# Twenty-four narrow row loads after the scores, and three steps of the first layer put elsewhere in its block

## The chip, the cores and the metric

The kernel runs on one core of one Trainium2 chip. The metric is the device time of one execution in microseconds (us). TensorE (PE) multiplies matrices, VectorE (DVE) and ScalarE (ACT) work on tiles, GpSimd (POOL) does a few small powers, and SyncE (SP) issues nearly all DMAs in one queue.

## The reference, cut to what matters

The program takes 8 sequences of 512 tokens with 128 features through two layers. The change touches only the first, and there both halves of it:

```python
# first layer, attention: 16 heads of width 8, causal
q = x @ W_q ; lat = layernorm(x @ W_dkv) ; k = lat @ W_uk ; v = lat @ W_uv
scores = einsum(rope(q), rope(k)) / sqrt(8)      # 512 x 512 for each head
out = softmax(where(causal, scores, -inf)) @ v @ W_o
# first layer, experts: 32 experts of width 64 and a shared one of width 128,
# 4 of 32 chosen for each token (groups of 8 first, then experts), on the same normed input
h = silu(x @ gate_w) * (x @ up_w) * routing_weight ; out += h @ down_w
# second layer: a gated delta rule with a short convolution, and two more expert blocks
```

## The kernel before, in words

Each layer is a loop of 8 blocks, one for a sequence; all blocks of the first layer run before all blocks of the second. `schedule_l0` writes out by hand the order of the steps of one block of the first layer. PE, ACT and DVE each walk through that list and run the steps that they have a part in; SP has a list of its own. Engines wait for each other by counting semaphores alone. A name such as `v_x1` or `p_score` is a semaphore that the engine of its first letter raises (`p_` PE, `a_` ACT, `v_` DVE, `g_` POOL), `d_` one that a DMA raises.

One block has two parts.

*Expert part.* For `p` from 0 to 16 (16 pairs of experts, then the shared one) `gu p` multiplies the normed input by a gate and an up matrix into banks 1 and 3 or 5 (L579, L582), ACT takes the silu of the gate (L1031), `hid p` on DVE multiplies it by the up product and by the routing weights (L1433, L1436), and `wbd p` multiplies by the down matrix into bank 7 (L591). The gate matrix of `p` waits for the silu of `p - 1`, since both use bank 1. Between these steps stand 64 `max` steps, four to each `p` from 1 to 16: PE computes one tile of 128 query rows of scores (L607), DVE takes its row maximum (L1444). PE may be two tiles ahead of DVE. After 32 maxima and after 64 the maxima are turned and written through DRAM into the query rows (`maxneg`, `maxrows`).

*Score part.* 48 `exp` steps: PE computes the scores again with the maximum already subtracted (L629, L634), ACT takes their exponential (L1040). After each 12 of them `pv` multiplies by the values (L647). The rest of the block follows: `nd` (L658), a reciprocal (L1466), `attn_out` (L665), and the sum that ends the block in the tile x1 (L1472).

The *front* of the next block (fnorm, fT, fq, flat, flatT, fk, fv, froute, fw) is a chain that makes the normed input and its transpose, q, k, v and the routing weights. In the loop it stands between the `exp` steps, with `fnorm` at the end of the expert part.

To keep precision with bf16 inputs, q and k are each split in three bf16 planes, and a score is the sum of the six products of planes whose numbers add up to at most 2. So each head has 48 contraction rows: 6 kinds of 8 rows. The tiles QS and KS hold them: 48 partitions at 0 for the even heads, 48 at 64 for the odd ones. DVE writes planes (`qs3`, `ks3`), SP copies them to DRAM and back. Before the change DRAM holds all six kinds of each row next to each other (L358, L363), so that one DMA fetches 48 partitions by 4 head pairs: 192 KB. Eight such loads make up a block's rows (L394). The first four, for heads 0 to 7, are issued once the planes are in DRAM and the score part has passed its middle; the last four once all 48 scores are computed. The `max` steps 0 and 32 wait for one half each (L604).

`gu 0` of the next block runs on PE ahead of `attn_out` (L557, L558). Its silu is the first instruction of ACT's loop body (L1017), ahead of the copy of x (L1019), which waits for x1, and of the copy of v out of its bank (L1022).

Of the kernel before, what the change touches and what calls it, by code (L numbers as in the profile page):

```python
# [16 lines left out]
P = 128  # L17
# [17 lines left out]
KINDS = 6  # L35
KROWS = KINDS * HD
# [30 lines left out]
    v_qs3 v_ks3 d_scrq d_scrk d_q0 d_k0 d_q1 d_k1 p_gate0 p_up0 v_w0 p_w0T v_wt v_flink p_v""".split()  # L67
# [27 lines left out]
def schedule_l0():  # L95


    order, n = [], 0
    for p in range(1, PR0 + 1):
        many = 4  # L100
# [16 lines left out]
    order += [("pv", NQ - 1), ("nd",), ("gu", 0), ("attn_out",)]  # L117
# [62 lines left out]
def build(nc, x_in, w_last, out, weights, scratch, per, sizes):  # L180
# [5 lines left out]
    with ExitStack() as ctx:  # L186
# [54 lines left out]
        for n in FIRST:  # L241
# [64 lines left out]
            v_lvar g_lrstd a_lexp v_lsfc v_w0 p_w0T v_wt v_qs3 v_ks3 d_scrq d_scrk d_q0 d_k0 d_q1 d_k1  # L306
            p_gate0 p_up0 p_gate p_up a_sg v_t v_hid p_down p_max v_max v_nm p_mT v_nmt v_nm3 d_scrm d_m d_m2
# [42 lines left out]
        def _(sp_):  # L350
# [33 lines left out]
            def scratch_in(half, b, k):  # L384
                if k and half:
                    sp_.wait_ge(*s["p_score"].at(b, 12 * NQ))
                pairs = slice(NP // 2 * half, NP // 2 * half + NP // 2)
                for name, scr, dst in (("q", scrq, QS), ("k", scrk, KS)):
                    if half == 0:
                        sp_.wait_ge(*s["d_scr" + name].at(b, 48, k))  # L390
# [1578 lines left out]
```

## Time and profile before

| What | Before |
|---|---|
| device time, median of 3 runs (lowest to highest) | 2824.74 us (2820.24 to 2826.4) |
| the profiled execution: device time | 2826.4 us |
| its span in the trace | 2824.6 us |
| first layer, 8 blocks, first `gu 1` to the end | 70.2 to 1056 us |
| PE busy | 2475.9 us, 88% of the span |
| DVE busy | 2023.5 us, 72% |
| ACT busy | 1136.4 us, 40% |
| DMA traffic | 152.01 MB, mean 54 GB/s |

The page splits the span into 40 slices; the first fifteen are the first layer. A timeline row gives start, length, engine, line and operation, and in square brackets the idle time ahead of it with its releaser. PEclk is the granted clock of TensorE as a share of 2.4 GHz.

### The profile page before, as it was taken

How to read it: one execution, taken by the hardware profiler on the slowest of the kernel's cores; microseconds unless marked ns; L12 is line 12 of the kernel's file. 1: busy time of each engine (PE TensorE's matmuls, PEld its weight loads, DVE VectorE, ACT ScalarE, POOL GpSimd, SP SyncE). 2: the span in 40 equal slices, each digit the busy share in tenths (PEclk: the TensorE clock that was granted, in tenths of full speed). 3: DMA queues.
4: the chain of work that ended last, by engine and by line, in shares of the span. 5: the costliest groups of instructions: out<-in, count | busy, mean ns of one | idle time of the engine just before them, and what ended most of it. 6: DMA issues, size and time to landing. Idle time of an engine off the chain costs nothing.

```text
span 2824.6 us, 48661 instructions
## 1 busy us (share of the span) xinstructions
PE 2475.9 (88%) x15408; PEld 1617.0 (57%) x15408; DVE 2023.5 (72%) x6329; ACT 1136.4 (40%) x2066; POOL 311.4 (11%) x236
## 2 busy tenths in 40 slices
PE   2989889898988978898898899899799899799898
PEld 1434344343444435685585586586586586586586
DVE  3858677586776758769668668768767867866966
ACT  0132232313223135445446446446446445435534
POOL 1000000000000002012012022021110210210211
PEclk9979989898898987899899899899999999899889
DMA  4231312223031222102101201201201101111110
GB/s 154 77 92 34 98 44 75 55 60 94 31 102 43 72 59 71 45 20 64 46 18 49 65 9 56 66 2 60 67 3 61 46 24 61 39 31 39 60 31 31
DMA packets 158271, 152.01 MB, mean 54 GB/s; under 512 B 81128, under 2 KB 122672, under 8 KB 157520
## 3 DMA queue, kind: packets, MB, share of 16 engines
q1 hardware_dynamic: 155024, 142.83, 17.8%
q10 hardware_dynamic: 3008, 6.36, 0.6%
q8 instruction: 105, 1.72, 0.3%
q14 instruction: 134, 1.10, 0.1%
HBM read 121.29 MB, written 27.85 MB: 53 GB/s over the span
## 4 chain that ended last, share of the span: by engine, by line
PE 56%; DVE 24%; issue 13%; DMA 2%; ACT 2%; SPq 1%; POOL 1%; DVEq 0%; ACTq 0%; POOLq 0%
PE bank L909 5%; PE bank L919 5%; PE bank L591 4%; PE bank L579 4%; PE bank L501 4%; PE bank L582 4%; DVE arena L1658 3%; PE bank L607 3%; DVE arena L1656 3%; DVE arena L1600 3%; PE bank L647 3%; DVE arena L1612 2%; PE bank L896 2%; PE bank L878 2%; PE bank L869 2%
## 5 line engine op out<-in xcount | busy, mean ns | idle before, releaser
L919 PEld LDWEIGHTS bank<-wring,arena 128*128 128x128 f32 x2048 | 279.9, 201 | 134.2 <-issue 127.4
L909 PE MATMUL bank<-arena,wring 128*128 128x512 f32 x512 | 299.4, 671 | 57.1 <-ACT arena L1161 57.1
L1161 ACT ACTIVATE arena<-bank,w_b 128x512 f32<-128x512 f32 x256 | 175.0, 687 | 376.4 <-PE bank L909 376.1
L919 PE MATMUL bank<-wring,arena 128*128 128x128 f32 x2048 | 284.1, 286 | 18.0 <-DVE arena L1771 15.8
L1600 DVE SCALAR_TENSOR_TENSOR arena<-bank,w_convw,arena 128x511 f32<-128x511 f32 (+2 forms) x384 | 254.8, 736 | 24.1 <-ACT arena L1071 24.1
L1444 DVE CUSTOM_DVE_ANT_0 bank<-bank,arena 128x128 f32<-128x128 f32 (+3 forms) x512 | 249.1, 492 | 0.0
L1040 ACT ACTIVATE arena<-bank 128x512 f32<-128x512 f32 (+1 forms) x384 | 172.7, 535 | 188.9 <-PE bank L634 187.3
L1031 ACT ACTIVATE arena<-bank 128x512 f32<-128x512 f32 x128 | 76.4, 597 | 395.8 <-PE bank L579 395.8
L501 PE MATMUL bank<-w_ident,arena 128*128 128x128 f32 (+2 forms) x652 | 126.5, 326 | 91.3 <-DVE arena L1340 51.3
L591 PE MATMUL bank<-arena 128*128 128x128 f32 x1088 | 157.6, 288 | 2.7 <-DVE arena L1429 2.7
L501 PEld LDWEIGHTS bank<-w_ident,arena 128*128 128x128 f32 (+2 forms) x652 | 82.8, 147 | 120.2 <-issue 47.6
L579 PE MATMUL bank<-arena 128*128 128x512 f32 x256 | 148.0, 661 | 0.0
L591 PEld LDWEIGHTS bank<-arena 128*128 128x128 f32 x1088 | 131.7, 191 | 21.0 <-issue 9.8
L909 PEld LDWEIGHTS bank<-arena,wring 128*128 128x128 f32 x512 | 87.0, 205 | 97.0 <-ACT arena L1161 70.3
L582 PE MATMUL bank<-arena 128*128 128x512 f32 x256 | 135.3, 610 | 8.2 <-ACT arena L1022 8.2
L1258 POOL TENSOR_TENSOR junk<-arena 128x512 f32<-128x512 f32 x64 | 65.2, 1039 | 700.4 <-DVE arena L1732 423.2
L724 PE MATMUL bank<-arena,w_Wqkvz 128*128 128x512 f32 x256 | 136.4, 659 | 0.0
L325 DVE TENSOR_TENSOR tick<-nhalf 128x1 f32<-128x1 f32 x600 | 94.0, 157 | 48.6 <-PE bank L607 41.9
L607 PE MATMUL bank<-arena 48*128 48x128 bf16 (+3 forms) x512 | 109.6, 307 | 15.5 <-DVE arena L1455 10.0
L1244 POOL TENSOR_TENSOR arena<-arena 128x512 f32<-128x512 f32 x64 | 92.3, 1474 | 276.4 <-ACT arena L1090 245.1
L607 PEld LDWEIGHTS bank<-arena 48*128 48x128 bf16 x512 | 36.3, 93 | 146.9 <-issue 70.5
L1773 DVE SCALAR_TENSOR_TENSOR arena<-bank,arena 128x128 f32<-128x128 f32 x224 | 63.1, 344 | 67.0 <-PE bank L919 49.5
(284 smaller groups left out, 4806.1 us busy)
## 6 DMA issues: line engine op xcount, KB each, us to landing
wring<-in_w_last SPq DMA_DIRECT2D x66, 512.0 KB, 3.8
arena<-scrw SPq DMA_DIRECT2D x260, 128.0 KB, 3.0
arena<-scrg SPq DMA_DIRECT2D x32, 512.0 KB, 5.5
arena<-scrq SPq DMA_DIRECT2D x36, 192.0 KB, 3.9
arena<-scrk SPq DMA_DIRECT2D x36, 192.0 KB, 4.6
scrn<-arena SPq DMA_DIRECT2D x64, 64.0 KB, 1.9
arena<-scrn SPq DMA_DIRECT2D x8, 512.0 KB, 3.7
scrx<-arena SPq DMA_DIRECT2D x8, 512.0 KB, 3.3
```

The lines of the kernel that those rows point to most:

```text
L501: return nc.tensor.transpose(dst, src, W["ident"][0:k, 0:k])
L579: mm(bk[:, :], W["gate0"][:, p, :] if p < PR0 else W["sg"][:], xnT, start=True, stop=True).then_inc(*s["p_gate"].up)
L582: mm(bk[:, :], W["up0"][:, p, :] if p < PR0 else W["su"][:], xnT, start=True, stop=True).then_inc(*s["p_up"].up)
L591: last = mm(bank[7][:, t * P:(t + 1) * P], HID[:, p % 2, t * P:(t + 1) * P], W["down0"][:, p, :] if p < PR0 else W["sd"][:], start=(p == 0 ...
L607: mm(bk[:, 0:w], QS[o:o + KROWS, h // 2, qt * P:(qt + 1) * P], KS[o:o + KROWS, h // 2, 0:w], start=True, stop=True, tile_position=(o, 0)). ...
L724: mm(bk[:, :], W["Wqkvz"][:, m * P:(m + 1) * P], zT, start=True, stop=True).then_inc(*s["p_qkv"].up)
L909: mm(bank[HBANK[f]][:, :], wring[:, e % 2, k * P:(k + 1) * P], xn1T, start=True, stop=True).then_inc(*s["p_fh"].up)
L919: last = mm(bank[OBANK[e]][:, t * P:(t + 1) * P], GH[:, f % 2, t * P:(t + 1) * P], wring[:, e % 2, FC * P + k * D:FC * P + (k + 1) * D], s ...
L1040: fn(PT[:, slot, col:col + w], bank[SBANK[n % 4]][:, 0:w], ACT.Exp, scale=float(HD) ** -0.5).then_inc(*s["a_p"].up)
L1161: fn(GH[:, f % 2, :], bank[HBANK[f]][:, :], ACT.Gelu_apprx_tanh, bias=W["b1"][:, f:f + 1]).then_inc(*s["a_gh"].up)
L1444: v.tensor_tensor_reduce(bk[:, 0:w], bk[:, 0:w], W["maskq"][:, S - w:S], 1.0, PAD, ALU.add, ALU.max, mx[:, col:col + 1]).then_inc(*s["v_ma ...
L1600: ins = v.scalar_tensor_tensor(out=cv[:, k:S], in0=bank[2 + m % 4][:, 0:S - k], scalar=W["convw"][:, m, 3 - k:4 - k], in1=cv[:, k:S], op0= ...
```

## The change

Four things change. (1) DRAM holds three planes of q and k instead of six kinds; QS and KS are filled by 24 loads of 8 partitions by 8 head pairs (64 KB each), all issued after the last score, and behind the first weights; `max 0` waits for all 24. (2) `gu 0` moves from ahead of `attn_out` to the head of the list, and its silu on ACT behind the two copies. (3) The maxima are dealt out anew: none at `p = 1`, six at `p = 2` and `p = 3`, four from then on. (4) `fnorm` moves from the end of the expert part to the end of `p = 10`; fT and fq stand ahead of the first `exp`, and the rest of the front moves up between the `exp` steps.

```diff
-KINDS = 6
-KROWS = KINDS * HD
+QSPLIT = (0, 0, 1, 0, 2, 1)
+KSPLIT = (0, 1, 0, 2, 0, 1)
+KROWS = 6 * HD
...
-    order, n = [], 0
+    order, n = [("gu", 0)], 0
     for p in range(1, PR0 + 1):
-        many = 4
+        many = 0 if p == 1 else 6 if p in (2, 3) else 4
...
+        if p == 10:
+            order.append(("fnorm",))
-    order += [("maxneg", 1), ("hid", PR0), ("wbd", PR0 - 1), ("maxrows", 1), ("wbd", PR0), ("fnorm",)]
-    ahead = {(0, 2): [("fT",)], (0, 4): [("fq",)], (0, 8): [("flat",)], (1, 2): [("flatT",)], (1, 6): [("fk",)],
-             (1, 10): [("fv",)], (1, 11): [("froute",)], (2, 6): [("fw",)]}
+    order += [("maxneg", 1), ("hid", PR0), ("wbd", PR0 - 1), ("maxrows", 1), ("wbd", PR0), ("fT",), ("fq",)]
+    ahead = {(0, 2): [("flat",)], (0, 9): [("flatT",)], (1, 1): [("fk",)], (1, 6): [("fv",)], (1, 7): [("froute",)],
+             (2, 3): [("fw",)]}
...
-    order += [("pv", NQ - 1), ("nd",), ("gu", 0), ("attn_out",)]
+    order += [("pv", NQ - 1), ("nd",), ("attn_out",)]
...
             def scratch_out(b, k):
+                planes = lambda scr, lo, hi: scr[lo:hi].rearrange("s p n -> p s n")
                 sp_.wait_ge(*s["v_qs3"].at(b, 1, k))
-                for t, planes in ((0, 3), (3, 2), (5, 1)):
-                    sp_.dma_start(scrq[:, t:t + planes, :], qs3[:, 0:planes, :]).then_inc(*s["d_scrq"].up16)
+                sp_.dma_start(planes(scrq, 0, 3), qs3).then_inc(*s["d_scrq"].up16)
                 sp_.wait_ge(*s["v_ks3"].at(b, 1, k))
-                for t, plane, times in ((0, 0, 3), (3, 1, 2), (5, 2, 1)):
-                    if k and plane == 2:
-                        sp_.wait_ge(*s["p_score"].at(b, 6 * NQ))
-                    sp_.dma_start(scrk[:, t:t + times, :], ks3[:, plane:plane + 1, :].broadcast_to((P, times, S))
-                                  ).then_inc(*s["d_scrk"].up16)
+                sp_.dma_start(planes(scrk, 0, 2), ks3[:, 0:2, :]).then_inc(*s["d_scrk"].up16)
+                sp_.wait_ge(*s["d_scrq"].at(b, 16, k))
+                sp_.dma_start(planes(scrk, 2, 3), ks3[:, 2:3, :]).then_inc(*s["d_scrk"].up16)
...
-            def scratch_in(half, b, k):
-                if k and half:
+            def scratch_in(b, k):
+                if k:
                     sp_.wait_ge(*s["p_score"].at(b, 12 * NQ))
...
+                for name, scr, dst, kinds in (("q", scrq, QS, QSPLIT), ("k", scrk, KS, KSPLIT)):
+                    if name == "k":
+                        sp_.wait_ge(*s["d_scrk"].at(b, 32, k))
                     for hh in range(2):
-                        part = bass.AP(tensor=scr.tensor, offset=(2 * pairs.start + hh) * KROWS * S,
-                                       ap=[[S, KROWS], [2 * KROWS * S, NP // 2], [1, S]])
-                        sp_.dma_start(dst[64 * hh:64 * hh + KROWS, pairs, :], part
-                                      ).then_inc(*s[f"d_{name}{half}"].up16)
+                        for t, kind in enumerate(kinds):
+                            rows = 64 * hh + HD * t
+                            part = bass.AP(tensor=scr.tensor, offset=kind * P * S + hh * HD * S,
+                                           ap=[[S, HD], [2 * HD * S, NP], [1, S]])
+                            sp_.dma_start(dst[rows:rows + HD, :, :], part).then_inc(*s["d_" + name].up16)
...
-            ahead_of_loop(scratch_out, first_rows, first_weights, last_rows)
+            ahead_of_loop(scratch_out, first_weights, scratch_in)
...
             with act.Fori(0, LOOPS) as b:
-                act.wait_ge(*s["p_o"].at(b, 0))
-                act.wait_ge(*s["p_gate0"].at(b, 1))
-                fn(SG[:, 0, :], bank[1][:, :], ACT.Silu).then_inc(*s["a_sg"].up)
                 act.wait_ge(*s["v_x1"].at(b, 0))
```

ACT's queue at the head of its loop, as it stood (`arena<-bank` at L1017 is the silu of `gu 0`, the load ahead of it the function table that silu needs):

```order
L1016 REGISTER_ALU [waits p_o]
L1017 ACT_TABLE_LOAD
L1017 ACTIVATE arena<-bank 128x512 [waits p_gate0]
L1019 ACTIVATE arena<-arena 128x512 [waits v_x1]
L1022 ACTIVATE arena<-bank 128x64x8 [waits g_init,p_v]
L1028 ISA
L1031 ACTIVATE arena<-bank 128x512 [waits p_gate]
```

And as it stands after the change (L1003 and L1007 are the two copies, L1014 the silus):

```order
L1003 ACTIVATE arena<-arena 128x512 [waits v_x1]
L1004 REGISTER_ALU
L1005 REGISTER_ALU [waits p_v]
L1007 ACTIVATE arena<-bank 128x64x8 [waits g_init,p_o]
L1011 ISA
L1014 ACT_TABLE_LOAD
L1014 ACTIVATE arena<-bank 128x512 [waits p_gate]
```

The table load and the first silu now stand behind the copy that waits for x1.

DVE's queue after the change at the end of `p = 10` (L1427 a row maximum, L1275 to L1323 `fnorm`, L1416 and L1419 `hid 10`):

```order
L1427 ISA bank,arena<-bank,arena 128x512
L1427 ISA arena 128x1
L1275 BN_STATS stats<-arena 128x6 [waits x_in]
L1275 BN_STATS stats<-arena 128x6 x3
L328 TENSOR_TENSOR tick<-nhalf 128x1 [waits v_flink]
L1278 BN_AGGR mv<-stats 128x2 x4
L1280 TENSOR_SCALAR var<-mv 128x4 [waits v_flink]
L1323 TENSOR_SCALAR arena<-arena,mv,rstd 128x128 [waits g_rstd]
L1323 TENSOR_SCALAR arena<-arena,mv,rstd 128x128 x3
L1416 TENSOR_TENSOR arena<-arena,bank 128x512 [waits p_down,v_hid,p_up,a_sg]
L1419 TENSOR_TENSOR arena<-arena 128x512 [waits d_wb3,v_t]
```

Before the change L1416's counterpart stood directly behind the row maximum, and these norm instructions behind the last copies of `maxrows 1`.

PE's queue after the change at the seam from the experts to the scores (L579 `wbd 16`, L495 fT, L509 and L510 fq, L616 and L621 scores, L516 and L518 flat):

```order
L579 MATMUL bank<-arena 128x128 [waits v_hid]
L579 MATMUL bank<-arena 128x128 x3
L509 MATMUL bank<-arena 128x512 [waits a_xnT]
L510 MATMUL bank<-arena 128x512
L616 MATMUL bank<-arena 128x512 [waits v_max]
L616 MATMUL bank<-arena 128x512
L516 MATMUL bank<-arena 128x32 [waits v_q]
```

Only the first rows of each step stand here. Before the change scores 0 to 3 stood ahead of fT, two more ahead of fq, four more ahead of flat.

## Rows read from the trace of the kernel before

**Rows 1.** The page: the chain by engine, then two groups (count, busy, mean ns, idle)

```profile
PE 56%; DVE 24%; issue 13%; DMA 2%; ACT 2%; SPq 1%; POOL 1%; DVEq 0%; ACTq 0%; POOLq 0%
L1444 DVE CUSTOM_DVE_ANT_0 bank<-bank,arena 128x128 f32<-128x128 f32 (+3 forms) x512 | 249.1, 492 | 0.0
L1040 ACT ACTIVATE arena<-bank 128x512 f32<-128x512 f32 (+1 forms) x384 | 172.7, 535 | 188.9 <-PE bank L634 187.3
```

**Rows 2.** Windows of one block of the first layer: stretch, length, busy of each engine, clock, DMA

```profile
core 0: us, PE busy (x) PEld busy (x) DVE busy (x) ACT busy (x) POOL busy (x), PEclk, DMA share, GB/s
440.30:563.40 123.10, 109.94 (x595) 52.44 (x594) 87.75 (x340) 35.98 (x71) 2.01 (x2) 0.89 0.23 66
```

**Rows 3.** Windows: two expert steps, then four stretches of one block

```profile
490.00:497.36 7.36, 7.36 (x33) 3.83 (x32) 6.81 (x29) 1.19 (x2) 0.00 (x0) 1.00 0.00 1
460.00:480.00 20.00, 18.63 (x77) 9.36 (x75) 16.80 (x69) 2.76 (x5) 0.00 (x0) 0.91 0.18 59
506.00:520.00 14.00, 11.21 (x60) 5.58 (x59) 5.58 (x24) 5.28 (x11) 1.01 (x1) 0.74 0.02 4
520.00:534.00 14.00, 12.40 (x54) 5.46 (x56) 10.05 (x26) 6.39 (x15) 1.01 (x1) 0.50 0.15 56
534.00:548.00 14.00, 11.88 (x119) 4.58 (x112) 8.28 (x52) 7.81 (x18) 0.00 (x0) 0.90 0.62 153
```

**Rows 4.** Timeline of ACT and DVE where one block ends and the next begins

```profile
555.48 1.28 ACT L1017 ACT_TABLE_LOAD   x1 [4.62 <-PE bank L647]
562.77 0.69 DVE L1472 TENSOR_TENSOR x<-arena,bank 128x512 f32<-128x512 f32 x1 [1.34 <-PE bank L665]
563.49 0.63 ACT L1019 ACTIVATE arena<-arena 128x512 f32<-128x512 f32 x1 [3.73 <-DVE x L1472]
564.51 0.58 ACT L1031 ACTIVATE arena<-bank 128x512 f32<-128x512 f32 x1
```

**Rows 5.** Timeline of ScalarE, a table load in the second layer

```profile
1125.57 1.28 ACT L1078 ACT_TABLE_LOAD   x1
1126.87 1.15 ACT L1078 ACTIVATE arena<-arena 128x512 f32<-128x512 f32 x2
```

**Rows 6.** Timeline of TensorE, the end of a block and gate 4 of the next

```profile
439.61 0.69 DVE L1472 TENSOR_TENSOR x<-arena,bank 128x512 f32<-128x512 f32 x1 [1.34 <-PE bank L665]
451.25 1.12 PE L579 MATMUL bank<-arena 128*128 128x512 f32 x2
```

**Rows 7.** Timeline of the end of the expert part and of the front

```profile
506.36 0.39 PE L629 MATMUL bank<-arena 51*128 51x512 bf16 x2
506.69 0.87 DVE L1292 BATCH_NORM_STATS2 stats<-arena 128x6 f32<-128x128 f32 x4
509.37 1.12 DVE L1340 TENSOR_SCALAR arena<-arena,mv,rstd 128x128 f32<-128x128 f32 x4 [1.12 <-POOL rstd L1212]
509.77 1.25 PE L501 MATMUL bank<-w_ident,arena 128*128 128x128 f32 x4 [2.15 <-DVE arena L1340]
540.94 0.33 PEld L501 LDWEIGHTS bank<-w_ident,arena 128*32 128x32 f32 x4 [0.24 <-DVE arena L1410]
549.60 0.28 PE L634 MATMUL bank<-arena,w_identb 128*128 128x128 bf16 x2
```

**Rows 8.** Issues by SyncE of the row loads, all blocks, with time to landing

```profile
L394 SPq DMA_DIRECT2D arena<-scrq x36: 315/460/664, 61.7 to 1042.0; - x36
L394 SPq DMA_DIRECT2D arena<-scrk x36: 302/443/1276, 64.2 to 1042.9; - x36
DMA to landing us min/median/max: 3.2/4.2/5.3
```

**Rows 9.** Windows: two microseconds in which four row loads land

```profile
552.00:554.00 2.00, 1.19 (x20) 0.41 (x16) 0.69 (x1) 0.00 (x0) 0.00 (x0) 1.00 1.12 172
```

**Rows 10.** Timelines: a row load ahead of the first block, and gate 4 of that block

```profile
72.76 1.07 SPq L394 DMA_DIRECT2D arena<-scrq  x2
82.91 1.12 PE L579 MATMUL bank<-arena 128*128 128x512 f32 x2
```

More of the change, by code:

```diff
@@ L422, in _ @@
                 scratch_out(b, 1)
-                first_rows(b, 1)
                 first_weights(b, 1)
-                last_rows(b, 1)
+                scratch_in(b, 1)
                 sp_.wait_ge(*s["v_x1"].at(b, 1))
@@ L550, in fw @@
                 last.then_inc(*s["p_w0T"].up)
-            def fgu(b, k):
-                pe.wait_ge(*s["a_p"].at(b, 0, k))
-                pe.wait_ge(*s["a_xnT"].at(b, 1, k))
-                if k == 0:
-                    pe.wait_ge(s["weights_m"].sem, 16 * len(MIDDLE))
-                mm(bank[1][:, :], W["gate0"][:, 0, :], xnT, start=True, stop=True).then_inc(*s["p_gate0"].up)
-                mm(bank[3][:, :], W["up0"][:, 0, :], xnT, start=True, stop=True).then_inc(*s["p_up0"].up)
-            ahead_of_loop(fT, fq, flat, flatT, fk, fv, fw, fgu)
+            ahead_of_loop(fT, fq, flat, flatT, fk, fv, fw)
             with pe.Fori(0, LOOPS) as b:
@@ L572, in after @@
                     return bank[i]
+                pe.wait_ge(*s["a_p"].at(b, 0))
+                pe.wait_ge(*s["a_xnT"].at(b, 1))
                 def gu(p):
                     if p == 0:
-                        fgu(b, 1)
-                        return
+                        pe.wait_ge(s["weights_m"].sem, 16 * len(MIDDLE))
                     bk = after("a_sg", p, 1)
@@ L580, in gu @@
                        ).then_inc(*s["p_gate"].up)
-                    bk = after(*(("a_v", 1) if p == 1 else ("v_t", p - 1)), 3 + 2 * (p % 2))
+                    bk = after(*((("a_sg", 0), ("a_v", 1))[p] if p < 2 else ("v_t", p - 1)), 3 + 2 * (p % 2))
                     mm(bk[:, :], W["up0"][:, p, :] if p < PR0 else W["su"][:], xnT, start=True, stop=True
@@ L599, in smax @@
                     o, w = 64 * (h % 2), P * (qt + 1)
-                    if n % 32 == 0:
-                        for name in ("d_q", "d_k"):
-                            pe.wait_ge(*s[name + str(n // 32)].at(b, 32))
                     if n == 0:
+                        pe.wait_ge(*s["d_q"].at(b, 16 * 12))
+                        pe.wait_ge(*s["d_k"].at(b, 16 * 12))
                         pe.wait_ge(*s["v_os"].at(b, 0))
@@ L1020, in _ @@
                 act.wait_ge(*s["p_v"].at(b, 1))
+                act.wait_ge(*s["p_o"].at(b, 0))
                 act.wait_ge(s["g_init"].sem, 3)
@@ L1025, in gu @@
                 def gu(p):
-                    if p == 0:
-                        return
-                    act.wait_ge(*s["p_gate"].at(b, p))
+                    act.wait_ge(*s["p_gate"].at(b, p + 1))
                     if p >= 2:
@@ L1423, in hid @@
                     dve.wait_ge(*s["a_sg"].at(b, p + 1, k))
[L1424 removed]
+                    dve.wait_ge(*s["p_up"].at(b, p + 1, k))
                     if p >= 2:
@@ L1499, in _ @@
             dve.wait_ge(*s["v_x1"].at(LOOPS, 0))
-            for n in ("d_q0", "d_k0", "d_q1", "d_k1"):
-                dve.wait_ge(*s[n].at(LOOPS, 32))
+            dve.wait_ge(*s["d_q"].at(LOOPS, 16 * 12))
+            dve.wait_ge(*s["d_k"].at(LOOPS, 16 * 12))
             v.memset(XT, 0.0)
@@ L1931, in program @@
     out = nc.dram_tensor("out", (B, S, D), F32, kind="ExternalOutput").ap()
-    scratch = (nc.dram_tensor("scrq", (P, KINDS, S), BF16, kind="Internal").ap(),
-               nc.dram_tensor("scrk", (P, KINDS, S), BF16, kind="Internal").ap(),
+    scratch = (nc.dram_tensor("scrq", (3, P, S), BF16, kind="Internal").ap(),
+               nc.dram_tensor("scrk", (3, P, S), BF16, kind="Internal").ap(),
                nc.dram_tensor("scrm", (3, NH * NT, P), BF16, kind="Internal").ap(),
```

15 lines of the change are left out of this document (3 added, 12 removed).

## The prediction, made before the changed kernel was run

> **What bounds the kernel now.** I read the chain of waits first: 56% of it is TensorE and 24% VectorE [rows 1]. The change touches the first layer alone, eight blocks of 123.1 us, so I took that layer apart by windows. In one block PE is busy for 109.9 us and DVE for 87.8 us [rows 2]. Within a block there are two regimes. In the steady expert part PE is busy for 7.36 of 7.36 us over two steps, while DVE works for 6.81 us of them [rows 3]: PE is the bound, DVE has only 0.27 us of slack in a step. In the score part neither is full (11.2 of 14 us and 12.4 of 14 us on PE), and the granted clock is 0.74 and then 0.50, that is 1.2 of 2.4 GHz, and back to 0.90 in the stretch behind [rows 3]: the bound there is the front, a chain that goes back and forth between PE, DVE, ACT and POOL. The timelines then gave the order at the seams.
>
> **The change, part by part.** The profiled execution took 2826.4 us, 1.7 us above the median of 2824.74; the sum is made against it, and the 1.7 us come off at the end. All times below named with a plus count from the end of x1, which was 563.46 in one block and 440.30 in another [rows 4, 6].
>
> *The first silu of a block.* Before, its table load (1.28 us) ran at 555.48, under `pv` and `nd`, and the silu of `gu 0` before x1 was done. After x1 ACT had only the two copies left: it was through at +1.05 us and took the silu of `gu 1` at once [rows 4]. Now ACT waits for x1, copies until +1.05 (some +1.15 with the drain of the second copy), loads the table until +2.45, and is done with silu 0 at +3.05. The gate product of `p = 1` waits for it (same bank). That product takes 1.12 us and a silu 0.6, so silu 1 ends at +4.9; gate and up of `p = 2` take 1 us each, so `max 0` can go at +6.9. Meanwhile the four maxima of `p = 1` no longer fill DVE. A maximum costs DVE 0.49 us [rows 1], so that in a step of 3.4 us (6.81 / 2) the rest, `hid`, is 1.4 us. Six maxima take 3.0 us: gate 3 goes at +10.1. Then `hid 2` and six more take 4.4 us and a little latency: gate 4 goes at +14.7. Before it went at 451.25, or +10.95 [rows 6]. Both have done the same 12 maxima by then. The lag is 3.7 us. PE is full behind that point and can't make it up: seven such starts cost 26 us. The six-maxima steps are included in that.
>
> The table load's price is from rows: the second layer has one of 1.28 us with the next activation 1.30 us behind its start [rows 5]. The Trainium skill ("ScalarE: Activation LUTs", section "What ACT_TABLE_LOAD costs") adds a drain of some 1.38 us to each switch of set. The row shows none, so it isn't in the sum; with it the starts would cost 11 us more.
>
> *The rows.* Bytes into QS and KS stay the same: 24 x 64 KB = 1.57 MB. What changes is when and how. Before, half of them landed under the score part. Now all 24 are issued behind the last score, which starts at 549.60 and ends at 549.88, 13.6 us ahead of x1 [rows 7]. An issue takes SP 0.45 us (0.46 and 0.44), 24 of them 10.8 us, and a load 4.2 us to land [rows 8]. If that were all, they would be there at +1.4, long before +6.9: zero cost is the lower end. The upper end: four loads of 48 partitions moved 172 GB/s with all 16 DMA engines busy (share 1.12) [rows 9]; if the rate fell with the partitions written, 8 of 48, to 29 GB/s, the rows would take 55 us and every block would wait 36 us. No row shows a load of 8 partitions. I take the value nearest to the row: each engine keeps its 10.75 GB/s (172 / 16), but a load of 8 rows of partitions has work for only 8 engines. That is 86 GB/s, 18.3 us for all. A load of 192 KB takes 1.1 us at 172 GB/s and landed at the earliest after 3.2 us [rows 8], so start and landing add 2.1 us. All are there at -13.6 + 18.3 + 2.1 = +6.8, just when `max 0` asks. I charge 1 us for seven blocks: 7 us. PE stands still while it waits, since `wbd 0` and all later products are behind `max 0` in its queue.
>
> The Trainium skill bears on the 8 engines ("DMA: Bandwidth & Descriptors", section "Why a DMA increments its semaphore by 16 and not by 1"): a DMA runs on the largest number of engines up to 16 that divides the slowest dimension of both sides, which is 16 for the 48 partitions and 8 for the new loads. No row here shows the count.
>
> *The first block.* Ahead of the loop the second half of the rows went out at 72.76, behind the first weights [rows 10]. Now all rows stand there. They land at 72.76 + 18.3 + 2.1 = 93.2, no work covers them, and gate 4 goes 7.8 us (14.7 - 6.9) behind `max 0`: at 101.0 and not at 82.91 [rows 10]. That is 18 us. With all 16 engines it would be 87.8 and 12.6 us.
>
> *The norm.* `fnorm` holds DVE from 506.69 to 510.49, 3.8 us, of which 1.1 us is a wait for POOL [rows 7]. It now stands between two steps in which PE has no idle time. PE can run on through gate, up, two score tiles and a `wbd`, then it needs a maximum that is queued behind the norm. Of 3.8 us the slack of one step covers 0.3: 3.5 us in eight blocks, 28 us. Bounds: 0 (if PE's lead covered all) and 3.8.
>
> *The front.* Here the change gains. fT waited 2.15 us for the norm and began at 509.77, and the chain from there to fw (540.94) took 31.2 us. Now fT can begin where score 0 did, at 506.36 [rows 7]. With the same chain fw comes 3.4 us earlier. But behind fw there are now 20 scores and not 16; at 0.54 us for an exponential [rows 1] four more take 2.1 us. The gain is 1.3 us if the clock stays low. If it stayed at 2.4 GHz, fq, flat and fk, some 9.5 us of products at 1.2 GHz, would take half, and the gain were some 6 us. I take 3 us, since PE starts the part without its first gap but has the later ones: -24 us in eight blocks.
>
> *The clock.* In the window that holds the turn of the first 32 maxima the clock is 0.91 over 20 us [rows 3], 1.8 us of PE time lost behind a short stall. The longer stall behind x1 and the one at the norm can each bring such a stretch: 0 to 3.6 us in a block. I take 1 us, 8 us in all.
>
> Taking half of the writes to DRAM away (3 planes, not 6 kinds) is worth nothing by itself: they ran under the score part.
>
> Sum: 26 + 18 + 7 + 28 + 8 - 24 = +63 us. 2826.4 + 63 - 1.7 is about 2888 us.
>
> **Rivals.**
> *The rows come in time everywhere.* For: SP's issue rate alone would allow it. Against: nothing but the missing row. It saves the 7 us and 5.5 us of the first block: 2876 us. This lies within the forecast's own range.
>
> *Narrow loads.* The 8 partitions of a load may share so few paths into SBUF that they are slower than half. For: even 48 partitions drew only 172 GB/s from busy engines. Against: several loads to different partitions are in flight together. With a quarter of 172 GB/s the rows take 36.6 us, 18.3 more in each of eight blocks: 2888 + 146 = 3034 us. This is what the Trainium skill's page "SBUF — State Buffer" (section "Door 1: The DMA port swizzle") would make of it: eight neighbouring partitions reach 2 ports, 48 from 0 or from 64 reach 8.
>
> *The norm costs nothing and the clock stays up.* This is the one on the other side. If PE's lead covers the norm (-28), no new stretch of low clock comes (-8), the front gains 6 and not 3 us (-24) and the rows land in time (-12), it is 2888 - 72 = 2816 us. What decides is the clock of the score part: it is 0.50 over 14 us now [rows 3]. Against: PE's full windows leave no room for 3.8 us on DVE.
>
> *Nothing moves.* The gain of the front equals the costs because the starts are hidden by work that I overlook: 2825 us. The timeline at the seam shows no such work.
>
> **How the numbers follow.** Forecast 2888 us with 0.55 (own range 2860 to 2925: the front from 1.3 to 6 us a block, the clock from 0 to 3 us). Rows in time 0.20. Narrow loads, in part or in full, 0.16. The other side 0.06, nothing 0.03. A measurement of this kernel can tell about 0.2% (6 us) from no change, so faster is 0.06, same 0.03, slower 0.91. The range 2848 to 2965 leaves out the faster case and most of the narrow one.
>
> **What would show it right or wrong.** In the profile after: the silu's table load behind the copy of v, and gate 4 near +14.7; an idle time of PE of about 3.5 us at the row maxima behind the norm; `max 0` without a long wait for the row loads in steady blocks, but with one of some 15 us in the first; the last score of a block 1 to 6 us nearer to the block's first one. A wait of 10 us or more at `max 0` in each block means narrow loads. A granted clock near 1.00 through the score part means the other side. If gate 4 lies near +11, I have the start wrong.

## The result, and the profile after

The changed kernel takes 2943.64 us (median of 4 runs, 2935.62 to 2960.23) against 2822.49 us (2817.32 to 2826.4) for the kernel before on the same chip. The ratio is 1.0438, with a 95% interval of 1.0389 to 1.0488. It is slower, by 121 us, where the sum had 63 us. The time lies inside the forecast range of 2848 to 2965 us, but above the likeliest case's own range (2860 to 2925). The profiled execution took 2956.49 us, 12.9 us above the median, so what is read from its trace is somewhat too large in sum.

The page after, where it answers to [rows 1] (groups: count, busy, mean ns, idle and its releaser), and its list of DMAs (KB each, us from issue to landing):

```profile
PE 47%; DVE 20%; issue 19%; DMA 7%; SPq 3%; ACT 2%; POOL 1%; DVEq 0%; ACTq 0%; POOLq 0%
L594 PE MATMUL bank<-arena 48*128 48x128 bf16 (+3 forms) x512 | 117.1, 328 | 93.3 <-DMA arena<-scrk 46.3
arena<-scrk SPq DMA_DIRECT2D x108, 64.0 KB
mid<-x SPq DMA_DIRECT2D x8, 256.0 KB, 11.6
```

DMA has gone from 2% of the chain of waits to 7%, SP's queue from 1% to 3%. The row maxima (L594) wait 46.3 us for the row loads. No such wait stood in the page of before. A store that SP issues behind the row loads (`mid`) now lands after 11.6 us, where it took 2.3 us.

One block of the first layer in windows, as in [rows 2 and 3]: the start up to gate 4, the expert part with the norm, 10 us of full steps, the front in two stretches, the last scores, the turn to the next block, and the whole block.

```profile
core 0: us, PE busy (x) PEld busy (x) DVE busy (x) ACT busy (x) POOL busy (x), PEclk, DMA share, GB/s
625.44:648.14 22.70, 15.43 (x44) 6.92 (x42) 9.30 (x39) 4.79 (x7) 0.00 (x0) 0.77 0.81 142
648.14:692.00 43.86, 39.05 (x162) 19.80 (x161) 38.05 (x160) 5.97 (x10) 1.01 (x1) 0.96 0.13 37
692.00:702.00 10.00, 10.00 (x41) 4.88 (x42) 9.19 (x38) 1.79 (x3) 0.00 (x0) 1.00 0.00 1
702.00:716.00 14.00, 11.56 (x77) 7.12 (x77) 7.85 (x32) 5.28 (x10) 0.60 (x1) 0.95 0.02 4
716.00:730.00 14.00, 12.30 (x52) 5.47 (x50) 10.76 (x37) 6.14 (x14) 0.40 (x1) 0.50 0.11 39
730.00:747.50 17.50, 14.97 (x143) 6.03 (x145) 6.85 (x34) 11.21 (x26) 0.00 (x0) 0.86 0.15 49
747.50:761.92 14.42, 10.20 (x90) 4.69 (x86) 6.12 (x5) 0.91 (x3) 0.00 (x0) 0.89 0.54 68
625.44:761.92 136.48, 113.51 (x596) 54.92 (x595) 88.12 (x340) 36.09 (x71) 2.01 (x2) 0.86 0.27 54
```

The block takes 136.5 us and not 123.1, with the same number of matmuls. Gate 4 comes 22.7 us behind the end of x1, before it was 11.0 [rows 6]. PE's busy time is up by 3.6 us against [rows 2] because the clock is lower: 0.86 and not 0.89. The late gate and the low clock are both visible at the start of the block:

```profile
625.48 0.63 ACT L1003 ACTIVATE arena<-arena 128x512 f32<-128x512 f32 x1 [13.55 <-DVE x L1455]
626.01 0.58 ACT L1007 ACTIVATE arena<-bank 128x512 f32<-128x512 f32 x1
626.61 1.28 ACT L1014 ACT_TABLE_LOAD   x1
627.91 0.60 ACT L1014 ACTIVATE arena<-bank 128x512 f32<-128x512 f32 x1
631.34 1.02 PE L570 MATMUL bank<-arena 128*128 128x512 f32 x2
637.08 0.29 PE L594 MATMUL bank<-arena 48*128 48x128 bf16 x2 [4.72 <-DMA arena<-scrk]
637.30 2.08 PE L579 MATMUL bank<-arena 128*128 128x128 f32 x8
641.20 2.07 PE L567 MATMUL bank<-arena 128*128 128x512 f32 x2
648.14 1.13 PE L567 MATMUL bank<-arena 128*128 128x512 f32 x2
```

ACT copies twice, loads the table, takes silu 0 (627.91). PE ends the up product of `p = 2` at 632.36 (631.34 + 1.02) and could take `max 0` there. It stands 4.72 us for the rows. When it goes on, a gate product takes 2.07 us and not 1.13, which is the 1.2 GHz level; products stay slow until some 645 us. The eight waits of this kind are 13.79 us in the first block and then 2.81, 5.96, 4.91, 4.72, 4.51, 4.94 and 4.67 us. At the end of the layer the same loads hold up the hand-over to the second layer:

```profile
1170.63 0.69 DVE L1455 TENSOR_TENSOR x<-arena,bank 128x512 f32<-128x512 f32 x1 [2.17 <-PE bank L652]
1171.50 0.41 SPq L421 DMA_DIRECT2D mid<-x  x1
1182.41 0.41 SPq L428 DMA_DIRECT2D x<-mid  x1
1182.95 3.47 DVE L1485 MEMSET arena<- 128x4096 f32 x1 [11.63 <-issue]
1186.48 0.80 DVE L1275 BATCH_NORM_STATS2 stats<-x 128x6 f32<-128x128 f32 x4
```

From the start of the last x1 to the first statistics of the second layer there are 15.9 us. In the trace of before there are 6.1 us (1054.27 to 1060.40).

### The profile page after: what moved, and what is told of

The parts are those of the page before. It is cut to its first block, busy times and chain, and to the rows that moved or that the text cites. A ratio compares the mean times of both kernels' runs of the same rounds, so it can differ in the third digit from the quotient of the medians.

```text
span 2954.7 us, 48826 instructions
## 1 busy us (share of the span) xinstructions
PE 2509.5 (85%) x15404; PEld 1639.9 (56%) x15404; DVE 2024.2 (69%) x6329; ACT 1137.4 (38%) x2066; POOL 311.4 (11%) x236
## 4 chain that ended last, share of the span: by engine, by line
PE 47%; DVE 20%; issue 19%; DMA 7%; SPq 3%; ACT 2%; POOL 1%; DVEq 0%; ACTq 0%; POOLq 0%
DMA arena<-scrk 5%; PE bank L896 4%; PE bank L906 4%; PE bank L495 4%; DVE arena L1641 3%; DVE arena L1639 3%; DVE arena L1583 3%; PE bank L579 3%; SPq L396 2%; PE bank L567 2%; DVE arena L1595 2%; PE bank L883 2%; PE bank L594 2%; PE bank L865 2%; PE bank L570 2%
## 5 line engine op out<-in xcount | busy, mean ns | idle before, releaser
L1014 ACT ACTIVATE arena<-bank 128x512 f32<-128x512 f32 x136 | 81.2, 597 | 527.4 <-PE bank L567 522.5
L1427 DVE CUSTOM_DVE_ANT_0 bank<-bank,arena 128x128 f32<-128x128 f32 (+3 forms) x512 | 249.1, 492 | 0.0
L594 PE MATMUL bank<-arena 48*128 48x128 bf16 (+3 forms) x512 | 117.1, 328 | 93.3 <-DMA arena<-scrk 46.3
L495 PE MATMUL bank<-w_ident,arena 128*128 128x128 f32 (+2 forms) x652 | 121.1, 318 | 84.3 <-DVE arena L1323 34.2
L567 PE MATMUL bank<-arena 128*128 128x512 f32 x272 | 172.3, 719 | 11.0 <-ACT arena L1014 11.0
L328 DVE TENSOR_TENSOR tick<-nhalf 128x1 f32<-128x1 f32 x600 | 93.9, 157 | 125.9 <-PE bank L594 116.7
L579 PE MATMUL bank<-arena 128*128 128x128 f32 x1088 | 167.5, 300 | 2.7 <-DVE arena L1412 2.7
L594 PEld LDWEIGHTS bank<-arena 48*128 48x128 bf16 x512 | 36.9, 94 | 234.7 <-issue 116.0
L570 PE MATMUL bank<-arena 128*128 128x512 f32 x272 | 155.3, 655 | 0.0
L579 PEld LDWEIGHTS bank<-arena 128*128 128x128 f32 x1088 | 140.8, 202 | 24.0 <-issue 11.3
L495 PEld LDWEIGHTS bank<-w_ident,arena 128*128 128x128 f32 (+2 forms) x652 | 81.5, 146 | 108.4 <-issue 57.5
L1756 DVE SCALAR_TENSOR_TENSOR arena<-bank,arena 128x128 f32<-128x128 f32 x224 | 63.1, 344 | 67.2 <-PE bank L906 46.3
```

Of the source, the lines that this page charges most:

```text
L495: return nc.tensor.transpose(dst, src, W["ident"][0:k, 0:k])
L567: mm(bk[:, :], W["gate0"][:, p, :] if p < PR0 else W["sg"][:], xnT, start=True, stop=True).then_inc(*s["p_gate"].up)
L570: mm(bk[:, :], W["up0"][:, p, :] if p < PR0 else W["su"][:], xnT, start=True, stop=True).then_inc(*s["p_up"].up)
L579: last = mm(bank[7][:, t * P:(t + 1) * P], HID[:, p % 2, t * P:(t + 1) * P], W["down0"][:, p, :] if p < PR0 else W["sd"][:], start=(p == 0 ...
L594: mm(bk[:, 0:w], QS[o:o + KROWS, h // 2, qt * P:(qt + 1) * P], KS[o:o + KROWS, h // 2, 0:w], start=True, stop=True, tile_position=(o, 0)). ...
L1427: v.tensor_tensor_reduce(bk[:, 0:w], bk[:, 0:w], W["maskq"][:, S - w:S], 1.0, PAD, ALU.add, ALU.max, mx[:, col:col + 1]).then_inc(*s["v_ma ...
```

## The experiments

Most of them put a part of the change into the kernel before, or take one out of the kernel after. Two (`front_behind_scores`, `front_ahead_of_pv`) try other places for the front, and two (`norm_in_three`, `change_mended`) mend what cost most. The code cuts are shortened. The table has the times, and from each trace the start of x1 in the first block and its mean distance from block to block, which is the price of a steady block. The last two columns are of one execution each. That of after lies 12.9 us above its median, that of `front_ahead_of_pv` 6 and that of `change_mended` 10.5 us below; the others are within some 4 us. Where a column and the medians differ, the medians count. A ratio whose interval leaves out 1 is called a difference here, though most are under 2%.

| kernel | median us | ratio to before [95%] | first x1 | block |
|---|---|---|---|---|
| before | 2822.5 | 1 | 196.3 | 122.6 |
| after | 2943.6 | 1.0438 [1.0389, 1.0488] | 215.0 | 136.5 |
| rows_old_after | 2877.5 | 1.0202 [1.0175, 1.0229] | 200.2 | 129.8 |
| rows_wide_late | 2888.1 | 1.0239 [1.0216, 1.0262] | 209.2 | 129.8 |
| rows_16_late | 2886.5 | 1.0236 [1.0213, 1.0259] | 211.7 | 129.6 |
| rows_alone_before | 2925.9 | 1.0384 [1.0343, 1.0425] | 210.7 | 133.6 |
| silu_maxima_alone | 2852.7 | 1.0110 [1.0087, 1.0134] | 194.1 | 127.4 |
| silu_alone | 2847.0 | 1.0098 [1.0073, 1.0122] | 194.4 | 126.3 |
| norm_front_alone | 2834.7 | 1.0053 [1.0033, 1.0072] | 196.8 | 124.5 |
| norm_alone | 2849.1 | 1.0093 [1.0079, 1.0108] | 198.8 | 125.9 |
| norm_in_three | 2805.8 | 0.9941 [0.9929, 0.9954] | 192.8 | 120.5 |
| front_behind_scores | 2837.4 | 1.0056 [1.0036, 1.0076] | 192.4 | 125.2 |
| front_ahead_of_pv | 2822.6 | 0.9998 [0.9988, 1.0009] | 191.7 | 122.9 |
| change_mended | 2856.9 | 1.0123 [1.0099, 1.0146] | 204.2 | 124.6 |

### The rows: lateness or width

`rows_old_after` is the kernel after with the row code of before. `rows_wide_late` and `rows_16_late` keep all loads behind the last score, but have six kinds in DRAM again and fetch 48 or 16 partitions at once:

```
-for hh in range(2):
-    for t, kind in enumerate(kinds):                       # 24 loads of 8 partitions
-        part = AP(scr, kind * P * S + hh * HD * S, [[S, HD], [2 * HD * S, NP], [1, S]])
+for hh, t in ...: # t in range(0, 6, KINDS_AT_ONCE)        # 4 loads of 48, or 12 of 16
+    part = AP(scr, hh * KROWS * S + t * HD * S, [[S, KINDS_AT_ONCE * HD], [2 * KROWS * S, NP], [1, S]])
```

> The kernel after, with the rows as the kernel before has them: six kinds in DRAM, eight loads of 48 partitions, half of them under the score part. Theory 1 (the rows are the largest part of the loss): in the kernel after, max 0 waits 4.7 us for them in a steady block (32.5 us over seven blocks), a stretch of low clock of some 3.3 us follows it (23 us), the first block waits 13.8 us, and the end of the layer 9.7 us. All of it goes: 79 us, so some 2865 us, and what is left against the kernel before is silu, maxima, norm and front, some 42 us. Theory 2 (the schedule is the loss, the rows only show where PE would wait anyway for the late silu): the wait moves to the silu chain, the time stays above 2920 us.

Measured: 2877.46 us, 66 us less than after. Theory 1 holds, its size was 79 us. Those 79 us were read from the trace of after, and between the two traced executions it is 79.7 us (2956.49 and 2876.79); the 13 us too many are what the traced execution of after lies above its median. A steady block falls by 6.7 us in the traces. 4.6 us is the wait. Up to gate 4 the low clock behind it adds some 3.5 us (gate 4 at +22.7 and not at +14.6), of which some 1.5 us come back later in the block.

> The kernel after, with the rows in six kinds in DRAM and four loads of 48 partitions x 8 pairs, all of them still behind the last score. It parts lateness from width. If width is the cause: at 172 GB/s the 1.57 MB take 9.1 us and 2.1 us for start and landing, so they are there 2 us ahead of x1 and no steady block waits; the first block still waits some 8 us; some 2873 us. If lateness is the cause (the memory or the queue is slower in the loop whatever the width): the wait at max 0 stays near 4.7 us and the time near 2944 us.

Measured: 2888.06 us, 15 us above the 2873 expected. The steady block takes 129.8 us, the same as with half of the rows early. Lateness costs a steady block nothing; it costs the first block (`max 0` waits 11.58 us there) and the median 10.6 us in all. The other 56 us of the rows' price are the width of the loads, or the layout in DRAM that goes with it (see below).

> The same with twelve loads of 16 partitions x 8 pairs, all late. Theory A (only the number of DMA engines counts: 8 rows keep 8 busy, 16 rows keep 16): the share of DMA doubles to about 1.1 while they load, the rate to 130 GB/s or more, max 0 waits for nothing in steady blocks, the time is that of the wide late loads within 5 us. Theory B (the few partitions of a load make every packet slower): the share doubles or not, but the rate stays below 100 GB/s, max 0 waits over 3 us, and the time is above 2910 us.

Measured: 2886.51 us, within 2 us of the wide loads, no wait in a steady block. Two microseconds of loading in a steady block of each, first after (24 loads of 8), then `rows_16_late`, then `rows_wide_late` (windows: DMA share and GB/s stand last):

```profile
753.23:755.23 2.00, 2.00 (x16) 0.38 (x10) 0.86 (x2) 0.00 (x0) 0.00 (x0) 1.00 0.57 68
```

```profile
719.95:721.95 2.00, 2.00 (x34) 0.85 (x26) 0.27 (x1) 0.00 (x0) 0.00 (x0) 1.00 1.14 128
```

```profile
719.62:721.62 2.00, 2.00 (x16) 0.38 (x10) 0.86 (x2) 0.00 (x0) 0.00 (x0) 1.00 1.14 167
```

From 8 to 16 partitions the share doubles (0.57 to 1.14), and the rate nearly so, 68 to 128 GB/s. From 16 to 48 the share stays and the rate rises by another 30%. So theory A holds for the first factor, and a part of theory B for the second: with 8, 16 and 16 engines at work, each moves 8.5, 8.0 and 10.4 GB/s with 8, 16 and 48 partitions. By the rule of the Trainium skill that the prediction cites ("DMA: Bandwidth & Descriptors", section "Why a DMA increments its semaphore by 16 and not by 1") these are 8 engines and then 16; the shares agree. By the port rule of the Trainium skill ("SBUF — State Buffer", section "Door 1: The DMA port swizzle") 8 partitions would be at a quarter of 48; the windows show 0.41 of it, so it does not set the rate here. One thing these runs do not part: the loads of 16 and 48 partitions read six kinds from DRAM, those of 8 read three planes, one of them three times and one twice. Eight partitions out of the six-kind layout were not tried, so the count of engines is shown, by the shares, but what else the layout adds or takes is not.

> The kernel before with the row part of the change alone: three planes in DRAM and 24 late loads of 8 partitions; silu, maxima, norm and front as before. There max 0 is asked for some 3 us behind x1, and the rows land some 11.5 us behind it: a wait of 8.5 us and a stretch of low clock of 3 us in seven blocks (80 us), 16 us in the first and 10 us at the end: theory 1 expects some 2930 us, nearly as slow as the whole change. Theory 2 expects less than 2860 us.

Measured: 2925.92 us (expected 2930). `max 0` waits 16.43 us in the first block and 7.90 to 10.14 us in the others. One of them:

```profile
756.22 0.29 PE L598 MATMUL bank<-arena 48*128 48x128 bf16 x2 [9.96 <-DMA arena<-scrk]
```

The row part alone costs 106 us here but 66 us in the kernel after: there the late silu hides some 4.5 us of every wait (9.2 against 4.6 us on average). Two edits that delay the same instruction do not add up.

### The start of a block: silu and maxima

`silu_maxima_alone` moves gu 0 and its silu behind x1 and deals 0, 6, 6, 4; `silu_alone` leaves the dealing:

```
-    order, n = [], 0
+    order, n = [("gu", 0)], 0
-        many = 4
+        many = 0 if p == 1 else 6 if p in (2, 3) else 4      # silu_maxima_alone only
-    order += [("pv", NQ - 1), ("nd",), ("gu", 0), ("attn_out",)]
+    order += [("pv", NQ - 1), ("nd",), ("attn_out",)]
```

> The kernel before with the start of a block as in the change: gu 0 and its silu behind x1, and maxima 0, 6, 6, 4; rows, norm and front as before. The whole schedule part (all but the rows) measured 7.0 us a block. My sum has 3.7 us a block here, from the silu chain, and the trace of the changed kernel adds 0.9 us, since attn_out ahead of x1 now runs at the low clock without gu 0 in front of it: 4.6 us in seven blocks and some 4 us in the first, 36 us in all. The rival (the start is hidden, and the norm with the front is the loss) expects under 12 us.

> The same with four maxima in every step as before, only gu 0 and its silu moved. The silu chain makes gate 1 and silu 1 some 2 to 3 us later. If the loss is that chain alone, this costs what silu and maxima cost together (36 us); if the dealing of 6 and 6 costs by itself, because DVE with six maxima is slower than PE, this costs some 20 us and the dealing the rest.

Measured: 2852.73 and 2847.04 us, so 31 us for both and 26 us for the silu alone. The dealing adds some 6 us by the medians, and the two intervals overlap (1.0087 to 1.0134 and 1.0073 to 1.0122), so its size is not settled; the traces have 1.1 us a block. The expectation for both (36 us) was near; for the silu alone the measurement lies between its two cases (36 and 20 us). TensorE in `silu_maxima_alone`, from attn_out to gate 4:

```profile
574.90 2.07 PE L659 MATMUL bank<-arena 128*128 128x128 f32 x8 [3.41 <-DVE arena L1458]
580.91 1.13 PE L573 MATMUL bank<-arena 128*128 128x512 f32 x2 [1.75 <-ACT arena L1021]
592.37 1.13 PE L573 MATMUL bank<-arena 128*128 128x512 f32 x2
```

The rows are attn_out, gate 1 and gate 4. x1 ends at 577.80, so gate 4 comes at +14.6, where the sum had +14.7. The first row is what the sum lacked. In the kernel before, gu 0 filled PE while DVE took its reciprocal, and the same step read:

```profile
561.48 1.16 PE L665 MATMUL bank<-arena 128*128 128x128 f32 x8 [1.49 <-DVE arena L1468]
```

Without gu 0 PE stands 3.41 us, and attn_out, which is on the path to x1, runs at the 1.2 GHz level: 2.07 us for its eight products and not 1.16.

### Norm and front

`norm_front_alone` has the norm at p = 10 and the new places of the front, `norm_alone` only the first:

```
+        if p == 10:
+            order.append(("fnorm",))
-    order += [..., ("wbd", PR0), ("fnorm",)]
+    order += [..., ("wbd", PR0)]
```

> The kernel before with the norm inside the expert part at p = 10 and the new places of the front, the rest as before. My sum: 3.5 us for the norm, 3 us back from the front, 0.5 of clock: +1 us a block, 8 us in all. The trace of the changed kernel adds 1.9 us a block, a stretch at the low clock behind the norm's wait: then +2.4 to 3 us a block, some 20 to 24 us.

> The kernel before with the norm at p = 10 alone, the front at its old places. The trace of the changed kernel has 3.4 us of waiting PE and some 1.9 us of low clock behind it, 5.3 us a block. Back comes fT's wait of 2.15 us, no more: +3 us a block, 25 us in all, some 2846 us. Norm and front together cost 13 us, so the front's new places would then be worth 12 us (1.5 us a block). If it costs no more than 13 us, the new places are worth nothing.

Measured: 2834.70 us, 13 us above before (expected 8, or 20 to 24), and 2849.13 us (expected 2846). So the norm costs 26.5 us with the front at its old places, and the front's new places give some 14 us back (11 us by the ratios). In the kernel after, the norm's place reads so:

```profile
677.18 0.86 DVE L1275 BATCH_NORM_STATS2 stats<-arena 128x6 f32<-128x128 f32 x4
679.86 1.11 DVE L1323 TENSOR_SCALAR arena<-arena,mv,rstd 128x128 f32<-128x128 f32 x4 [1.12 <-POOL rstd L1195]
682.69 0.56 PE L594 MATMUL bank<-arena 48*128 48x256 bf16 x2 [3.44 <-DVE arena L1427]
683.18 1.50 PE L567 MATMUL bank<-arena 128*128 128x512 f32 x2
684.47 1.91 PE L570 MATMUL bank<-arena 128*128 128x512 f32 x2
```

PE stands 3.44 us, and the products behind it take up to 1.91 us and not 1.02 (L570 in a full step). If the wait brings the low clock, cutting the hold of DVE should save more than its own length. `norm_in_three` does that on top of `norm_front_alone`:

```
-        if p == 10:
-            order.append(("fnorm",))
+        if p in (9, 10, 11):
+            order.append(("fnorm", p - 9))      # stats; aggregate and variance; normalize
```

> Norm and front as in the change, silu, maxima and rows as before, but the norm is cut into three: stats at p = 9, aggregate and variance at p = 10, normalize at p = 11. DVE no longer stands 1.1 us for POOL, and each piece (0.9, 0.7 and 1.1 us) meets the slack of its own step. If the price of the norm is one long hold of DVE, with PE's wait and the low clock behind it, PE waits at most some 0.7 us three times and the clock stays up: 2 to 3.5 us a block less than norm and front in one piece, some 2812 us, faster than before by 0.3%. If DVE has no slack at all and each delay adds up, it saves the 1.1 us of POOL alone: some 2826 us.

Measured: 2805.80 us, 29 us less than in one piece and 0.6% faster than the kernel before (ratio 0.9941, interval 0.9929 to 0.9954). The three pieces, and PE around the last:

```profile
468.89 0.87 DVE L1341 BATCH_NORM_STATS2 stats<-arena 128x6 f32<-128x128 f32 x4
475.01 0.40 DVE L1346 BATCH_NORM_AGGREGATE mv<-stats 128x2 f32<-128x6 f32 x4
477.53 0.56 PE L609 MATMUL bank<-arena 48*128 48x256 bf16 x2 [0.52 <-DVE arena L1457]
478.02 1.12 PE L581 MATMUL bank<-arena 128*128 128x512 f32 x2
478.68 1.11 DVE L1353 TENSOR_SCALAR arena<-arena,mv,rstd 128x128 f32<-128x128 f32 x4
481.77 0.39 PE L609 MATMUL bank<-arena 48*128 48x512 bf16 x1 [0.41 <-DVE arena L1457]
482.64 1.12 PE L581 MATMUL bank<-arena 128*128 128x512 f32 x2
```

PE waits 0.52, 0.41 and 0.16 us. Its gates behind the second and third piece keep their 1.12 us; the first piece falls into a stretch that was slow already, behind the turn of the first maxima (the gate at 468.23 takes 1.87 us). Cutting the norm took 29 us off over eight blocks, 3.6 us a block, more than the 2.4 us of waiting that it saves. The rival in the expectation, that only the 1.1 us in which DVE stands for POOL would be saved, had 2826 us and falls. That the same DVE work in three pieces is nearly free was in none of the prediction's cases. The three pieces with the front at its old places were not run, so what they cost by themselves is not measured.

### Could the front gain without moving the norm?

```
-    ahead = {(0, 2): [("fT",)], (0, 4): [("fq",)], (0, 8): [("flat",)], (1, 2): [("flatT",)], (1, 6): [("fk",)],
-             (1, 10): [("fv",)], (1, 11): [("froute",)], (2, 6): [("fw",)]}
+    ahead = {(0, 5): [("fT",)], (0, 6): [("fq",)], (0, 10): [("flat",)], (1, 4): [("flatT",)], (1, 8): [("fk",)],
+             (2, 0): [("fv",)], (2, 1): [("froute",)], (2, 8): [("fw",)]}      # front_behind_scores
+    ahead = {(0, 5): [("fT",)], (0, 6): [("fq",)], (0, 10): [("flat",)], (1, 2): [("flatT",)], (1, 7): [("fk",)],
+             (1, 10): [("fv",)], (1, 11): [("froute",)], (2, 6): [("fw",)]}    # front_ahead_of_pv
```

> Not a part of the change: the kernel before with the norm at its old place, and fT and all steps of the front behind it moved three scores back (fT behind the sixth score and not the third). Before, PE waits 2.15 us at fT for the norm and ACT 2.54 us. If that gap can be filled with scores that have to be done anyway, three exponentials of 0.54 us leave the end of the score part: 1.0 to 1.6 us a block faster, 8 to 13 us in all, some 2809 us. The rival: the front's own chain bounds the part and ends later by what the scores hold PE up at the low clock: no change or slower.

Measured: 2837.39 us, slower by 0.6%. My theory fell. TensorE in that kernel:

```profile
637.91 1.10 PE L501 MATMUL bank<-w_ident,arena 128*128 128x128 f32 x4 [1.19 <-DVE arena L1340]
656.46 4.50 PE L647 MATMUL bank<-arena 128*32 128x512 f32 x32
661.47 1.15 PE L543 MATMUL bank<-arena 32*128 32x128 f32 x8
668.57 1.04 PE L501 MATMUL bank<-w_ident,arena 128*32 128x128 f32 x4 [2.26 <-DVE arena L1410]
```

fT stands 1.19 us and not 2.15 as in [rows 7], so that part worked. But fv (L543) now runs behind pv 0 (L647), which takes 4.5 us, most of it at the low clock, and what follows is late.

> The trace of front_behind_scores showed what went wrong: fT came as early as before and flat 2 us earlier, but fv had moved behind pv 0, which takes 4.5 us at the low clock. Here fT stands behind the sixth score, and fk, fv and fw stay ahead of pv 0 and pv 1 as before. If the place of pv was the fault: 1 to 2 us a block faster than before, some 2810 us. If filling the wait with scores is itself worth nothing (the stretch of low clock moves along and takes the gain back): within 3 us of before or slower.

Measured: 2822.60 us, ratio 0.9998 (0.9988 to 1.0009): the same. With fv back ahead of pv 0 the loss of the first try is gone. flatT, fk and fw moved with it, so that pv was the fault is likely, not shown alone. The rival holds for the second try: a gap filled ahead of the front is not time won at the end. Why the last score does not come earlier stays open.

### Does it add up?

> The whole change, mended in the two places that cost most: the rows in twelve late loads of 16 partitions (as in rows_16_late, 2886.5 us) and the norm in three pieces (as in norm_in_three). If the parts add up, the three pieces take off the 29 us that they took off norm and front (2834.7 to 2805.8): some 2858 us, still slower than before by 1.2%, and what is left is the start of a block with the silu behind x1 (31 us) and the first block's wait for the rows (some 10 us), less the front's gain. If the norm's wait and the other stalls share one stretch of low clock, so that the parts don't add up, it comes out above 2868 us.

Measured: 2856.92 us (expected 2858). With 16 partitions to a load and the norm in three pieces the whole change still costs 1.2%. The steady block takes 124.6 us in the trace, 5 us less than in `rows_16_late`, but that execution lies 10.5 us below its median; by the medians the three pieces give 30 us, 3.7 us a block, the same as on top of `norm_front_alone`. What is left is the start (31 us) and the late rows (9 us, `rows_16_late` against `rows_old_after`; `max 0` waits 9.38 us in the first block), less the 17 us of `norm_in_three`. That is 23 us, where 32 were measured: again some 9 us that no part run alone holds. The expectation was met because it was built on `rows_16_late`, which has them in it.

## Why the prediction was right, and where it was not

The side was right, and the order of the sum's terms was not. The time lies in the forecast range, but it is the case of narrow loads, in part, that came true, with a chance of 0.16, and the range was said to leave most of that case out. That it held is in part luck. Step by step:

*First silu of a block.* The mechanism and its numbers held: table load behind the copy of v, silu 0 done at +3.07, up 2 through at +6.9, gate 4 at +14.6 where no rows are waited for. The 26 us measured 31. What the sum lacked is attn_out at the low clock ahead of x1, 0.9 us a block, a piece in front of the place where I had started to count; the first block gives some 2 us back (x1 at 194.1 and not 196.3). There is no drain at the table load: it starts at 626.61, the next activation at 627.91, 1.30 us later. That agrees with [rows 5] and not with the extra 1.38 us of the Trainium skill ("ScalarE: Activation LUTs", section "What ACT_TABLE_LOAD costs"). (The 11 us that the prediction gives for it count eight starts; its 26 us count seven.)

*The rows: this term was mis-sized.* The step "each engine keeps its 10.75 GB/s" failed. In the steady loop 8 engines moved 68 GB/s and not 86, 8.5 GB/s each. 1.57 MB at 68 GB/s take 23.1 us, with the 2.1 us of start and landing 25.2 us behind the last score, so +11.6 and not +6.8. The trace has 25.9 us from the first issue to `max 0` (747.47 to 773.35), and the wait that follows is 4.6 us on average. I had placed the landing just where `max 0` asks, and charged 1 us. At such a point every further microsecond of transfer is paid in full, so the term needed a price on its late side and not a point. Of the bounds that I gave (0 to 36 us a block) the upper end came from the rate falling with partitions; the measured fall was 0.41 and not 0.17. With the wait goes a low clock of some 2 us net and, at the end of the layer, a hand-over that is 10 us longer; the sum had neither. I had 7 us and the first block's 18; `rows_old_after` says 66 us for both.

*First block.* Gate 4 went at 99.99; I had 101.0. The term was right to a microsecond, but by two errors that cancel: the rate there was 136 GB/s and not 86, so `max 0` went at 89.49 and not at 93.2, and from there to gate 4 it took 10.5 us and not 7.8, at the low clock. All of this term belongs to the rows: with the rows as before, `silu_maxima_alone` has its first x1 at 194.1, ahead of before.

*Norm.* 3.5 us of waiting PE expected, 3.44 measured. Behind it come slow products, some 1.9 us, and cutting the hold in three takes nearly all of both away.

*Front.* The last score comes 41.7 us behind the start of the last `wbd` (705.75 to 747.4); before it was 44.6 us (505.27 to 549.88). That is a gain of 2.9 us, where 3 were expected. Norm and front together cost 13 us by the medians; with the clock's 8 us the sum had 12.

*Clock.* I charged 1 us a block. The runs show a low stretch behind each of the three new stalls: some 1 us ahead of x1, 2 us behind the wait for rows, 2 us behind the norm. Together that is 5 us a block. Net of what the front gained, PE's busy time is up by 3.6 us in the block shown and by 33.6 us in all (2475.9 to 2509.5), 4.2 us a block. So the clock came out at or past my upper end of 3.6 us, not at 1. Where it lies in a part whose run I name above, it is in that run's number.

So the 58 us that were missing are, by the runs: 41 in the rows (66 against 7 + 18), 5 in the start (31 against 26), 1 in norm, front and clock (13 against 12), and some 13 us that no single term holds. (They add up to 60; the medians of before differ by 3 us between the chips, 2819.66 and 2822.49.) Start alone and norm with front alone cost 31 and 13 us, but together (`rows_old_after` against before) 58 us. Some 6 us of these 13 lie in the first block, whose x1 comes at 200.2 and not near 194.6 as the two alone would give, and some 3.5 us in the seven steady blocks (129.8 and not 129.3 each). In the first block of `rows_old_after` a gate behind the turn of the first maxima takes 1.75 us, where it takes 1.12 in each of the two alone, and from that turn to the row maximum behind the norm it is 14.1 us and not 12.4 as in `norm_front_alone`. So a low clock that neither part brings alone is 1.7 of the 6 us; the other 4 stay open, and the last 4 of the 13 are within what the medians can tell.

The rivals: "narrow loads" named the right cause, with a fall that was too large (a quarter of the rate; 3034 us). "Rows in time" is excluded by the 46.3 us of waits, "nothing moves" by the time. The other side needed the norm hidden and the clock up; cut in three, the norm is nearly hidden, and `norm_in_three`, without the changes to rows and silu, is the one kernel faster than before.

## What to carry to other kernels

When a transfer lands in your sum exactly when it is asked for, treat its rate as the main risk: find a row with the same number of partitions to a load, or price the wait for a rate some 20 to 50% lower. Give a DMA at least 16 rows in its slowest dimension: 12 loads of 16 partitions, from the six-kind layout, cost this kernel 57 us less than 24 loads of 8 with the same bytes into SBUF. On an engine that is full, insert foreign work in pieces that fit the slack of a step, and count for each longer stall of PE not only the wait but the slow products behind it, here half as much again.

## What the runs showed of the hardware

The same 24 loads of 8 partitions ran twice as fast ahead of the first block as in the loop, at the same share of DMA. Windows of after, ahead of the first block's maxima and at the end of the fifth block:

```profile
79.00:81.00 2.00, 0.00 (x0) 0.00 (x0) 0.00 (x0) 0.00 (x0) 0.00 (x0) 0.66 0.56 136
749.23:751.23 2.00, 1.19 (x24) 0.42 (x18) 0.69 (x1) 0.00 (x0) 0.00 (x0) 1.00 0.56 67
```

With 16 partitions it was 160 and 128 GB/s, with 48 it was 152 and 167. So the loads of 8 and 16 partitions lost in the loop, the narrower ones more, and those of 48 did not. The DMA engines are as busy in both, so each packet took longer. At 79 us no compute engine is at work, at 749 us PE and DVE are. But the low rate doesn't need them. In `rows_alone_before` all compute engines stand while the last rows and the weights issued behind them come in, once in the loop and once ahead of the first block:

```profile
750.00:754.00 4.00, 0.00 (x0) 0.00 (x0) 0.00 (x0) 0.00 (x0) 0.00 (x0) 0.50 1.12 117
84.00:88.00 4.00, 0.00 (x0) 0.00 (x0) 0.00 (x0) 0.00 (x0) 0.00 (x0) 0.50 0.93 191
```

With no compute engine at work the loop still has 117 GB/s where the other place has 191, though its DMA engines are busier. The mix of rows and weights may differ between the two. What makes the difference stays open.
